# Keys and values projected in plain fp32 inside the merges and the sparse feed-forward's loop, queries rewritten, decode pipelined, first attention's transposes rewritten

### Which function is being tuned?

```python
def xattn0(q, ctx, gamma):      # 8 "heads" of 64 rows; the attention is over the 512 columns
    qk = einsum('bhdq,bhdl->bhql', qh, kh) / sqrt(64)
    return gamma * einsum('bhql,bhdl->bhdq', softmax(qk), vh)

def ffn0(x):                    # 8 experts, top 2 of a softmax router; LoRA deltas on all weights
    gup = x @ (gate_up[e] + 2 * A[e].T @ B[e].T);  h = silu(gate) * up
    y = h @ (down[e] + 2 * A2[e].T @ B2[e].T)      # weighted sum over the two chosen experts

def xattn1(x, cond):            # 16 heads of 32, all 2048 tokens against all 2048
    q = x @ Wq + bq;  k, v = split(cond @ Wkv + bkv)
    q, k = fq_sym(q * scale, axis=-1), fq_sym(k, axis=-1)      # 8-bit grid, one scale per token and head
    v = fq_sym(v, axis=tokens)                                  # 8-bit grid, one scale per column
    return fq_unsigned(softmax(q k^T)) @ v @ Wp + bp

def ffn1(x):                    # weights are looked up: W = lut[idx], 16 values, inner width 1376
    return (silu(x @ W(gate_idx).T) * (x @ W(up_idx).T)) @ W(down_idx).T
```

### What was edited?

- First attention: the transposes of the probabilities used to be products with a diagonal matrix of 1/sum (`rdg`, built by DVE). Now the probabilities are scaled first, one half by ACT (`scaled0`) and one by DVE, and PE does a plain transpose.
- After the first attention each tile of x is also written to DRAM; X's buffer then holds the weights and the work of the keys. x is read back before the slots' results are added.
- Keys and values are projected in plain fp32 (four products per tile, one rounding less than with the split parts, no high and low parts to make). Four key tiles are done between the merges, one in front of every 12; the other 12 key tiles go one to each even slot from slot 0, the 16 value tiles one to each odd slot. Values go to DRAM and come back. `slot_turn`, `hidden_turn` and `down0` have one PSUM bank each where they had two.
- The separate stage for keys and values is gone. The slots' results are gathered and added in four blocks of four tiles, two ahead of the queries and two within their loop.
- Queries: the bias goes into the product as two rows, the bias copy and two of the conversions go to ACT, loops are unrolled.
- The look-up has two buffers for indices and results and three for the comparisons: the indices of the next piece are requested a piece ahead, and a comparison is issued before the addition that precedes it in order. The sort is issued within piece 5, the gathering within piece 12.

```diff
 TOPK = 2
+MERGES = [(2 * (n % 4) + (n // 4) % 2, n // 8) for n in range(E * WPARTS)]
 SLOTS = (T * TOPK + E * (P - 1)) // P
...
+            def x_out(t):
+                sp.wait_ge(S["o0_used"], t + 1)
+                sp.dma_start(x1_d[t], X[:, t]).then_inc(S["x1_saved"], 16)
...
-            def look_up(k, n):
-
-                gp.wait_ge(S["ix_in"], 16 * k + 16)
-                gp.sem_inc(S["gp_passed"], 1)
-                ch.enter(4 + per * k)
-                for j in range(LUT):
-                    dst = dec[:, 0:n] if j == 0 else pick[:, j % 2, 0:n]
-                    ch.link(nc.gpsimd.tensor_scalar(dst, ix[:, 0:n], float(j), lut[:, j:j + 1], ALU.is_equal, ALU.mult))
-                    if j:
-                        ch.link(nc.gpsimd.tensor_tensor(dec[:, 0:n], dec[:, 0:n], pick[:, j % 2, 0:n], ALU.add))
-
...
+            def decode(k, between=None):
+
+                base, n = 4 + per * k, columns(k)
+                here, value = ix[:, k % 2, 0:n], dec[:, k % 2, 0:n]
+
+                def chosen(j, dst):
+                    return nc.gpsimd.tensor_scalar(dst, here, float(j), lut[:, j:j + 1], ALU.is_equal, ALU.mult)
+
+                if k == 0:
+                    indices_in(0)
+                indices_in(k + 1)
+                gp.wait_ge(S[f"ix_in{k % 2}"], 16 * (k // 2) + 16)
+                weights_free(k)
+                chosen(0, value).then_inc(S["pool_own"], 1)
+                gp.wait_ge(S["pool_own"], base)
+                chosen(1, pick[:, 1, 0:n]).then_inc(S["pool_own"], 1)
+                for j in range(1, LUT):
+                    if between and j == between[0]:
+                        between[1]()
+                    if j + 1 < LUT:
+                        if j >= 2:
+                            gp.wait_ge(S["pool_own"], base + 2 * j - 2)
+                        chosen(j + 1, pick[:, (j + 1) % 3, 0:n]).then_inc(S["pool_own"], 1)
+                    gp.wait_ge(S["pool_own"], base + 2 * j)
...
-            for n in range(11):
-                if n == 6:
-                    sort_tokens()
-                decode(n // WPARTS, n % WPARTS, n == 0, n)
-            results_in()
-            for n in range(11, 3 * WPARTS):
-                decode(n // WPARTS, n % WPARTS, False, n)
-            with gp.Fori(3, NG1 - 1) as g:
-                for c in range(WPARTS):
-                    decode(g, c, False, g * WPARTS + c)
-            for i, cols in enumerate(CHUNKS):
-                decode_tail(i, cols)
+            between = {5: (10, sort_tokens), 12: (4, results_in)}
+            for k in range(full + len(CHUNKS)):
...
             def turn0(m):
-                pe.wait_ge(S["rdg_ready"], m + 1)
+                pe.wait_ge(S["p_ready0"], m + 1)
+                pe.wait_ge(S["p_ready1"], m + 1)
                 if m >= 1:
                     pe.wait_ge(S["pt_a"], m)
                     pe.wait_ge(S["pt_b"], m)
                 for h in range(2):
                     for lc in range(DC):
-                        r = nc.tensor.matmul(bank(4 + h)[:, lc * P:(lc + 1) * P], pr[:, m % 2, h, lc * P:(lc + 1) * P], rdg[:, m % 2, h],
-                                             start=True, stop=True)
+                        r = nc.tensor.transpose(bank(4 + h)[:, lc * P:(lc + 1) * P], pr[:, m % 2, h, lc * P:(lc + 1) * P], idf[:])
                 r.then_inc(S["pt_done"], 1)
...
+            def k_project(t, v=0):
+                pe.wait_ge(S[f"c_in{t % 2}"], 16 * (t // 2) + 16)
+                if v:
+                    pe.wait_ge(S["v_added"], v)
+                if t == 0:
+                    pe.wait_ge(S["wk_in"], 16)
+                else:
+                    pe.wait_ge(S["kf_ready"], t)
+                for c in range(DC):
+                    m = nc.tensor.matmul(bank(5), kC[:, t % 2, c * P:(c + 1) * P], kW[:, c], start=(c == 0), stop=(c == DC - 1))
+                m.then_inc(S["k_done"], 1)
+
+            def k_turn(t):
+                pe.wait_ge(S["kp_ready"], t + 1)
+                if t:
+                    pe.wait_ge(S["kt_out"], t)
+                for k in range(3):
+                    o = bank(7 if k == 2 else 1).bitcast(BF16)
+                    for c in range(DC):
+                        at = (D if k else 0) + c * P
+                        m = nc.tensor.transpose(o[:, at:at + P], kP[:, t % 2, k, c * P:(c + 1) * P], idb[:])
+                m.then_inc(S["kt_done"], 1)
+
+            def v_project(t):
+                pe.wait_ge(S[f"cv_in{t % 2}"], 16 * (t // 2) + 16)
+                if t == 0:
+                    pe.wait_ge(S["wv_in"], 16)
+                else:
+                    pe.wait_ge(S["v_added"], t)
+                pe.wait_ge(S["kf_ready"], min(KFRONT + t + 1, NT))
+                for c in range(DC):
+                    m = nc.tensor.matmul(bank(5), vC[:, t % 2, c * P:(c + 1) * P], vW[:, c], start=(c == 0), stop=(c == DC - 1))
+                m.then_inc(S["v_done"], 1)
+
+            for n, (e, c) in enumerate(MERGES):
+                if n % (E * WPARTS // KFRONT) == 0:
+                    t = n // (E * WPARTS // KFRONT)
+                    k_project(t)
+                    if t:
+                        k_turn(t - 1)
                 rows = slice(2 * R * (e // 2), 2 * R * (e // 2) + 2 * R)
                 if n >= 4:
                     pe.wait_ge(S["merged"], n - 3)
-                nc.tensor.matmul(bank((2, 3, 6, 7)[n % 4]), lA[rows, c * P:(c + 1) * P], lB[rows, e % 2, 0 if c < DC else 1],
+                if n == 3:
+                    pe.wait_ge(S["slots_ready"], 1)
...
+                t = KFRONT + j // 2
+                if j % 2 == 0 and t <= NT:
+                    k_turn(t - 1)
+                    if t < NT:
+                        k_project(t, j // 2)
+                if j % 2 and j // 2 < NT:
+                    v_project(j // 2)
...
+            def q_project(t):
                 pe.wait_ge(S["qx_ready"], t + 1)
-                if not first:
-                    pe.wait_ge(S["q_used"], t - 1)
+                if t >= 2:
+                    pe.wait_ge(S["q_ints"], t - 1)
+                o = bank(2 + t % 2)
+                for n in range(2):
+                    nc.tensor.matmul(o, onesr[0:1], bqr[0:1, n], start=(n == 0), stop=False)
                 for c in range(DC):
-                    m = mm3(bank(2 + par), CH[:, par, c], CL[:, par, c], wH0[:, c], wL0[:, c], c == 0, c == DC - 1)
+                    m = mm3(o, CH[:, t % 2, c], CL[:, t % 2, c], wH0[:, c], wL0[:, c], False, c == DC - 1)
                 m.then_inc(S["q_done"], 1)
 
...
+            def scaled0(m):
+                act.wait_ge(S["r_ready"], m + 1)
+                nc.scalar.activation(pr[:, m % 2, 0], pr[:, m % 2, 0], ACT.Copy, scale=rsm[:, m % 2, 0:1]).then_inc(S["p_ready0"], 1)
...
@@ -1181,11 +1252,7 @@
                 dve.wait_ge(S["exp_done"], m + 1)
                 nc.vector.reciprocal(rsm[:, m % 2], psm[:, m % 2]).then_inc(S["r_ready"], 1)
                 dve.wait_ge(S["r_ready"], m + 1)
-                if m >= 2:
-                    dve.wait_ge(S["pt_done"], m - 1)
-                for h in range(2):
-                    r = nc.vector.tensor_scalar(rdg[:, m % 2, h], idf[:], rsm[:, m % 2, h:h + 1], None, ALU.mult)
-                r.then_inc(S["rdg_ready"], 1)
+                nc.vector.tensor_scalar(pr[:, m % 2, 1], pr[:, m % 2, 1], rsm[:, m % 2, 1:2], None, ALU.mult).then_inc(S["p_ready1"], 1)
 
             def turned0(m):
...
+            def k_scale(t):
+                dve.wait_ge(S["k_done"], t + 1)
+                nc.vector.tensor_tensor(kF, bank(5), kB, ALU.add).then_inc(S["kf_ready"], 1)
+                dve.wait_ge(S["kf_ready"], t + 1)
+                ch.link(nc.vector.tensor_reduce(kq[:, 0], heads(kF), AX.X, ALU.max, apply_absolute_value=True))
+                ch.link(nc.vector.tensor_scalar(kq[:, 2], kq[:, 0], 1.0 / QMAX, SMIN, ALU.mult, ALU.max))
+                ch.link(nc.vector.reciprocal(kq[:, 1], kq[:, 2]))
+
+            def k_ints(t):
+                ch.link(nc.vector.tensor_tensor(heads(kI), heads(kF), by_head(kq[:, 1]), ALU.mult))
+                ch.link(nc.vector.tensor_tensor(heads(kD), heads(kI), by_head(kq[:, 2]), ALU.mult))
+
+            def k_parts(t):
+                if t >= 2:
+                    dve.wait_ge(S["kt_done"], t - 1)
+                ch.link(nc.vector.tensor_copy(kP[:, t % 2, 0], kD))
+                ch.link(nc.vector.tensor_tensor(kF, kD, kP[:, t % 2, 0], ALU.subtract))
+                ch.link(nc.vector.tensor_copy(kP[:, t % 2, 1], kF))
+                nc.vector.tensor_tensor(kP[:, t % 2, 2], kF, kP[:, t % 2, 1], ALU.subtract).then_inc(S["kp_ready"], 1)
+                dve.wait_ge(S["kp_ready"], t + 1)
+
+            def v_add(t):
+                dve.wait_ge(S["v_done"], t + 1)
+                if t == 0:
+                    dve.wait_ge(S["bias_in"], 32)
+                else:
+                    dve.wait_ge(S["vmx_ready"], t)
+                if t >= 2:
```

(166 more changed lines are left out.)

460 lines of the change are left out of this document (189 added, 271 removed).

### What did one profiled run look like?

How to read it: one execution, slowest core, us unless ns; L and a number is a source line. 1 busy time by engine, 2 the same in 40 slices (tenths; PEclk the granted TensorE clock), 3 DMA queues, 4 the chain that set the end, 5 groups by cost and what they waited for, 6 DMA issues and landing times.

```text
span 2306.8 us, 40844 instructions
## 1 busy us (share of the span) xinstructions
PE 1928.9 (84%) x14598; PEld 1298.0 (56%) x14598; DVE 1608.9 (70%) x2831; ACT 1061.4 (46%) x1622; POOL 1808.0 (78%) x1167
## 2 busy tenths in 40 slices
PE   5999979799995446465888888888888899999997
PEld 3555573344444335343566656555665667777775
DVE  6877745222227899898999999999999684343333
ACT  3444420011112111113999999999999622111120
POOL 6877788788888588888888888888788888888700
PEclk9999955699997767677999999999999899999998
DMA  3443410422224622102001100110011010101001
GB/s 105 135 152 119 147 36 35 148 95 92 91 83 130 167 58 59 44 25 55 27 27 41 30 18 27 41 30 27 28 41 41 11 36 11 37 28 37 10 12 73
DMA packets 91129, 138.86 MB, mean 60 GB/s; under 512 B 42720, under 2 KB 44784, under 8 KB 90176
## 3 DMA queue, kind: packets, MB, share of 16 engines
q1 hardware_dynamic: 80576, 102.57, 14.4%
q0 software_dynamic: 10368, 33.83, 4.6%
HBM read 84.34 MB, written 49.94 MB: 58 GB/s over the span
## 4 chain that ended last, share of the span: by engine, by line
DVE 41%; PE 19%; issue 3%; ACT 1%; DMA 0%; DVEq 0%; POOL 0%; SPq 0%; ACTq 0%
DVE sc L1581 26%; PE PS L273 6%; PE PS L275 6%; PE PS L274 6%; DVE pt L1594 2%; DVE ki L1422 1%; DVE ksc L1417 1%; DVE kf L1433 1%; DVE vii L1498 1%; DVE HL L1266 1%; DVE ksc L1418 1%; DVE ksc L1421 1%; PE PS L855 1%; DVE kd L1441 1%; PE PS L844 1%
## 5 line engine op out<-in xcount | busy, mean ns | idle before, releaser
L474 POOL TENSOR_SCALAR pick<-ix,lut 128x512 f32<-128x512 int32 (+1 forms) x495 | 996.1, 2012 | 104.0 <-POOL dec L476 97.3
L476 POOL TENSOR_TENSOR dec<-dec,pick 128x512 f32<-128x512 f32 (+1 forms) x495 | 638.2, 1289 | 91.9 <-POOL pick L474 91.9
L1581 DVE TENSOR_SCALAR_CACHE_REDUCE sc<-PS,nsq 128x1024 f32<-128x1024 f32 x512 | 634.7, 1277 | 4.3 <-PE PS L844 3.8
L1089 ACT ACTIVATE ei<-sc,nb 128x2048 int16<-128x2048 f32 x256 | 523.5, 2045 | 15.9 <-DVE nb L1586 14.2
L844 PE MATMUL PS<-KS,QS 96*128 96x512 bf16 x1024 | 312.6, 388 | 84.8 <-DVE sc L1581 65.4
L855 PEld LDWEIGHTS PS<-idb,ei 128*128 128x128 bf16 x4096 | 245.3, 98 | 103.2 <-ACT ei L1089 42.4
L855 PE MATMUL PS<-idb,ei 128*128 128x128 bf16 x4096 | 274.9, 220 | 17.3 <-ACT pt L1097 15.7
L1097 ACT COPY pt<-PS 128x512 int32<-128x512 int32 x448 | 250.3, 621 | 1.0 <-PE PS L855 1.0
L868 PEld LDWEIGHTS PS<-VK,pt 128*128 128x128 f16 x4096 | 140.3, 96 | 60.2 <-issue 0.4
L972 ACT COPY xT<-PS 128x512 f32<-128x512 f32 x39 | 22.8, 586 | 302.8 <-PE PS L696 302.8
L474 POOL TENSOR_SCALAR dec<-ix,lut 128x512 f32<-128x512 int32 (+1 forms) x33 | 67.7, 2052 | 115.8 <-DMA ix<-in_idx 101.9
(11 more groups left out here) (213 smaller groups left out, 3183.8 us busy)
## 6 DMA issues: line engine op xcount, KB each, us to landing
xs_scratch<-WM SPq DMA_DIRECT2D x39, 256.0 KB, 3.7
xs<-xs_scratch SPq DMA_DIRECT2D x39, 256.0 KB, 2.8
ys_scratch<-ys SPq DMA_DIRECT2D x39, 256.0 KB, 2.0
WM<-in_gup SPq DMA_DIRECT2D x8, 1024.0 KB, 7.2
ix<-in_idx POOLq DMA_DIRECT2D x30, 256.0 KB, 3.3
w_scratch<-dec POOLq DMA_DIRECT2D x30, 256.0 KB, 2.4
WR<-w_scratch SPq DMA_DIRECT2D x5, 1536.0 KB, 6.4
kt_scratch<-kts SPq DMA_DIRECT2D x48, 128.0 KB, 2.1
```

The lines of the kernel that those rows point to most:

```text
L474: ch.link(nc.gpsimd.tensor_scalar(dst, ix[:, 0:n], float(j), lut[:, j:j + 1], ALU.is_equal, ALU.mult))
L476: ch.link(nc.gpsimd.tensor_tensor(dec[:, 0:n], dec[:, 0:n], pick[:, j % 2, 0:n], ALU.add))
L1089: nc.scalar.activation(ei[:, k % 2], sc[:, k % 4], ACT.Exp, bias=nb[:, k % 4:k % 4 + 1], scale=-1.0, accum_out=es[:, par, q:q + 1]).then_i ...
L1581: nc.vector.tensor_scalar(sc[:, k % 4, half * 1024:(half + 1) * 1024], score_slot(half), nsq[:, par, q:q + 1], FMAX, ALU.mult, ALU.min, ac ...
```

### What were the times without the change?

| what | us |
|---|---|
| median of 3 runs | 2311.36 (2311.03 to 2313.59) |
| the profiled execution | 2308.32, its span 2306.8 |
| busy: PE / DVE / ACT / POOL | 1928.9 / 1608.9 / 1061.4 / 1808.0 |
| first attention | 0 to about 302 |
| router, sort and merges | to about 441 |
| loop over the 39 slots | to about 692 |
| keys and values, with the gathered results added to x | to about 945 |
| queries | to about 1081 |
| second attention | to about 1815 |
| output projection and second feed-forward | to 2307 |
| POOL's idle time in front of its look-ups, over the span | 104.0 before the comparisons (101.9 before the first of a piece on its indices' transfer in the waits), 91.9 before the additions |
| SyncE's wait for the last looked-up piece | 92.0, ending at about 2190 |

### What was expected?

No engine was taken to bound the whole kernel; each stage has its own limit. Terms: 253 - 115 - 17 - 30 + 5 = 96 us saved, some 10 us lost in the first attention; forecast 2230 us, range 2195 to 2275.

### Faster or slower?

Change in run time: -3.4%.

The kernel after takes 2228.51 us in the median of four runs (2224.10 to 2236.75), the kernel before 2311.20 us beside it: a ratio of 0.9659 with a 95% interval of 0.9643 to 0.9675, 83 us or 3.4% faster. The profiled execution after took 2225.24 us, its span is 2223.2 us (2306.8 before).

The account below looks back on a forecast made before the run.

Parts of the forecast that it names:

- The step that carries the gain: Keys' and values' own stage: bound by VectorE, 692 to 945 us; removing it takes 253 us off the path.
- The loop, forecast to grow by about 115 us: Slots' loop: products of 28 tiles at 3.6 us each, with the turning of 12 key tiles, add about 115 us.
- the step that TensorE bounds the loop: Slots' loop: TensorE busy in 226.2 of 240 us, so the new products are added there in full; VectorE has room.
- The queries, forecast 5 us shorter: Queries' stage: stays bound by VectorE and takes 5 us less.
- The sort and the merges, forecast 17 us longer for four key tiles: Merges, 1.5 us each at half clock: key tiles cost some 30 us, about 13 hidden behind the sort, 17 us left.
- The first attention, forecast 10 us longer: First attention: a step of about 4.5 us against 4.4 before, some 10 us lost.
- The ring that was named: First attention: turning, ScalarE's copy, next exps with their sums and ScalarE's scaling form one ring of about 4.5 us.
- its warning: First attention: TensorE, no longer full, falls to half clock; its 4.3 us per step become 7, kernel about 2390 us.
- The work left bare after the loop, forecast 30 us: After the slots' loop: gathering of eight tiles, their sums and norm stand bare, about 30 us.
- The look-up: pipelining necessary, not profitable: Look-up: waits shrink; slack before the last group (92 us of waiting, about 75 us before use) makes this necessary, not profitable.
- The way to the other side, half clock in the first attention: First attention: strongest contrary case, TensorE at half clock, 7 us per step, kernel about 2390 us; slower overall 0.07.

### Why the prediction came out right, and which of its terms did not

**The main cause of the measured outcome.** The keys' and values' own stage was held by VectorE (185.9 of 205 us in its middle); the change lays that work beside TensorE's work in the loop over the slots, where VectorE had room. The 254.5 us from the loop's end to the queries fell to 34.9, and the loop grew by 143.7: 76 of the 83 us. The other stages nearly cancel: 15.0 us less in the first attention, 9.4 less in the sort and the merges, 19.3 more in the queries. That it is the place and not the arithmetic was shown by the kernel before with plain fp32 alone, in the old stage: 2299.78 us, 8 us faster, with VectorE as busy as ever (184.4 of 205 us).

**The total was right, 2230 forecast and 2228.51 measured, but by terms that missed on either side.** The step that carries the gain, the stage's 253 us off the path against the products' time in the loop, was right. That the total came within 2 us is luck: two terms were 24 and 29 us too favourable, two 25 and 26 us too unfavourable. (The forecast's terms add up to 86 us saved, which is 2225 us; it stated 2230.)

- *The loop, forecast to grow by about 115 us, the new products' time.* It grew by 143.7. The products were sized well, 119.8 us. What failed is the step that TensorE bounds the loop, so that the products are added in full and nothing else is: TensorE also waits for a slot's tokens, 39.3 us against 12.0 before, because SyncE issues their load only after the copy of another slot's result, which VectorE now makes later. With that load moved one slot ahead in SyncE's program the kernel took 2174.32 us, 54 less, and TensorE was busy 99.77 of 100 us in the loop's middle. And with three of four key and value products left out the kernel gained only 34 us, 17 of them in the loop, where 68 us of products were gone: in this loop time did not follow TensorE's products.
- *The queries, forecast 5 us shorter.* They took 19.3 us longer (154.4 against 135.1). The forecast counted only the first eight tiles' sums, in front of the queries; the other eight lie within them, and there the two additions and the statistics of a tile cost VectorE 7.6 + 8.6 + 5.6 = 21.8 us. VectorE's busy time in the stage is still lower, 108.8 against 117.3 us, but it now waits, mostly for ScalarE's rounded copies (22.4 us) and for the products (11.8). How much of the 19 us is either was not measured.
- *The sort and the merges, forecast 17 us longer for four key tiles.* They became 9.4 us shorter. The forecast kept two things as they were. One is the sort: before, GpSimd began it at 394.0 us, behind six whole pieces of the look-up, and the loop waited for it; now it begins at 338.6, and the merges end the stage. The other is the price of the merges, 72.9 us of TensorE for the 48. The change also puts them into another order (`MERGES`, the first line of the diff): before, 24 merges in a row took their factors from the same 32 rows (partitions), now four in a row take them from four different groups of 32 rows. The trace shows such products side by side. The first line is of the kernel before, the others of the kernel after (start, length, what; then the group of the merges from 330 to 416 us):

```profile
359.18 13.17 PE L688 MATMUL PS<-lB,lA 32*128 32x512 f32 x19
...
358.30 1.14 PE L783 MATMUL PS<-lB,lA 32*128 32x512 f32 x8
...
L783 PE MATMUL PS<-lB,lA 32*128 32x512 f32 x96 | 32.5, 970 | 22.6 <-DVE WM L1483 22.4 <-DVE slot L1423 0.2
```

  One record takes 1056 ns in the median in both kernels, but eight of them (four merges) are done in 1.14 us after, where 19 took 13.17 before. So TensorE is busy with the merges for 32.5 us instead of 72.9, which pays for the keys' products (23.4 us), their turning (2.5) and most of the 22.4 us in which it now waits for VectorE, which has the keys' work in front of a merge's addition. From the product that counts the tokens to the last merge's addition they took 82 us, against 79 with no key tile among them. No run has the old order with the rest of the change, so what the order alone is worth in the total was not measured.
- *The first attention, forecast 10 us longer.* It became 15.0 us shorter. The ring that was named (turning, ScalarE's copy, the next exps and their sums, ScalarE's scaling) is what bounds it, but it was mis-sized: 3.73 us a step, not 4.5. The chain of waits shows it whole:

```profile
157.42 1.11 PE PS L615 x8
158.53 0.02 issue
158.55 0.02 ACT PT L1019
158.57 0.46 issue
159.03 1.45 ACT pr L1006 x4
160.48 0.62 ACT pr L1012
161.10 0.04 issue
161.15 1.11 PE PS L615 x8
```

  Eight transposes take 1.11 us, where 1.3 were forecast; the copy counts 0.5 before the exps start; the two exps with their sums 1.45, where the mean times of the four instructions add up to 1.8; the scaling 0.62. And the step of before, in full swing, was 4.05 us (four steps from 81.4 to 97.6 us): the forecast's 4.4 (4.3 in its warning) lies near the whole stage's length over its 64 steps, 292.2/64 = 4.6, with its slow beginning. With the diagonal products put back the stage ended 20 us later and the kernel took 2255.08 us.
- *The work left bare after the loop, forecast 30 us:* 34.9 measured.
- *The look-up: pipelining necessary, not profitable.* With the serial form put back into the kernel after, it took 2243.81 us, 15 more. Necessary holds: the last group of the second feed-forward then waited 13.9 us for its weights. Not profitable holds in part: of the 17.7 us between the two profiled executions 6.3 were lost ahead of the last stage, with the sort begun at 367.0 instead of 338.6 us and the gathering at 828.1 instead of 812.1. The waits did shrink: before, GpSimd idled 104.0 us in front of the later comparisons of the pieces, 115.8 in front of the first ones (101.9 of it for indices; this is no part of the 104.0) and 91.9 in front of the additions, after it 38.9, 6.3 and 34.3. In the kernel after GpSimd comes to the gathering 61.7 us too early, and its last addition starts at 1985 us.
- *The way to the other side, half clock in the first attention,* did not happen: with TensorE busy 42.64 of 50 us there (150 to 200 us) the granted clock was 1.00.

### What carries over to other kernels?

Work that holds one engine in a stage of its own can be laid beside a stage that another engine holds, and then costs there what it needs of that other engine; price it so, and then look for what else the host stage waits for. A load that stands in its issuer's program behind a wait for a late store is part of the loop's ring, even with two buffers as here: each thing that delays the store delays the load, and moving the load ahead of that wait was worth 54 us here. Price every line of a change: the new order of the merges, one line of the diff, took 40 us of TensorE's time out of them, and the forecast kept their old price. A chain through several engines should be sized from a timeline of one step, not from mean durations added up, and a stage's step time from its steady part.

### What did the runs show of the hardware that was not expected?

- Reading the sum of an exp cost almost nothing where another exp follows: two exps of 128x512 (0.69 us each) and two reads (0.20 to 0.21 us each) stood in the chain for 1.45 us, not 1.79. In the timeline of before, the second exp starts 0.67 us after the first.
- An fp32 transpose of 128x128 costs about half of an fp32 product of the same shape: eight transposes took 1.11 us, eight products with the diagonal 2.05 us, both at a granted clock of 1.00.
- Four fp32 products over 32 rows each, from four different groups of rows, ran side by side: eight records of 1056 ns in 1.14 us, where products that followed one another on the same rows took 13.17 us for 19 records.
- Waiting cost more than the wait: taking 39.3 us of TensorE's waits out of the loop shortened it by 55 us. From 500 to 680 us the granted clock was 0.98 and then 0.91 with these waits in the loop and TensorE busy 88% of the time, and 1.00 without them and TensorE full; in the whole loop four groups of its work then took 12.7 us less. The loop of before, with TensorE busy 94% of the time, had 1.00 as well.
